# First attention: sixteen runs written out in place of an engine loop of three rounds

## The diff under test

The function `runs`, which calls an engine's body for each run, now calls it sixteen times with the run's number as a constant. The bodies themselves, the semaphores, the tiles and the other engines' loops stay as they are.

```diff
     def runs(eng, body):
 
 
-        body(0, 0, 0, 0)
-        with eng.Fori(0, RUNS // 4 - 1) as i:
-            for k in (1, 2, 3, 4):
-                body(i * 4 + k, i + k // 4, k // 2 % 2, k % 2)
-        for n in range(RUNS - 3, RUNS):
+        for n in range(RUNS):
             body(n, n // 4, n // 2 % 2, n % 2)
```

## The program it belongs to

```python
q = _l2norm(q); k = _l2norm(k)              # (1, 8 heads, 4096, 32)
attn = jnp.einsum('bhsd,bhtd->bhst', q, k) * temperature[None]
attn = jax.nn.softmax(attn, axis=-1)
out = jnp.einsum('bhst,bhtd->bhsd', attn, v)
out = out.transpose(0, 2, 1, 3).reshape(b, c, h, w)
out = jnp.einsum('oc,bchw->bohw', w_proj, out)
...
x = x + _L0_conv_ref(_gn(x), ...)           # first layer
t = t + _L1_attn_ref(_ln_t(t), ...)         # second layer: attention with top 32
t = t + _L1_ffn_ref(_ln_t(t), ...)          # and a mixture of eight experts
```

## Baseline

| | before |
|---|---|
| median of three | 2922.34 us |
| the profiled execution's own time | 2923.43 us |
| its span in the trace | 2921.6 us |
| PE busy | 2667.5 us (91%) |
| ACT busy | 2139.6 us (73%) |
| DVE busy | 2334.0 us (80%) |
| exponentials of the first attention (ACT, L489, 1024 of them) | 1052.8 us, 1163 ns each |
| idle time of ACT just before them, through PE at L588 | 37.7 us |
| scores (PE, L588) | 571.7 us busy |
| weighted values (PE, L601) | 538.0 us busy |

### Profiler output for the unedited kernel

How to read it: one execution, slowest core, us unless ns; L and a number is a source line. 1 busy time by engine, 2 the same in 40 slices (tenths; PEclk the granted TensorE clock), 3 DMA queues, 4 the chain that set the end, 5 groups by cost and what they waited for, 6 DMA issues and landing times. The chain is left out here.

```text
span 2921.6 us, 70982 instructions
## 1 busy us (share of the span) xinstructions
PE 2667.5 (91%) x24258; PEld 1843.1 (63%) x24258; DVE 2334.0 (80%) x4825; ACT 2139.6 (73%) x3183; POOL 955.2 (33%) x875
## 2 busy tenths in 40 slices
PE   5879999999999999978889999999999958999998
PEld 2343333333333334435578988989889857999998
DVE  6848888888889898866767777777777736999997
ACT  1269999999999999961067767777677745777775
POOL 1300000000000000000034544545445456999997
PEclk9999999999999999989999999999999978999999
DMA  2279101010101010013000000000000016777775
GB/s 108 81 217 324 50 2 31 3 31 2 31 2 31 2 31 2 2 54 117 26 10 25 23 25 23 26 24 22 24 24 26 22 50 200 223 221 220 226 226 130
DMA packets 169351, 212.95 MB, mean 73 GB/s; under 512 B 15872, under 2 KB 153472, under 8 KB 167040
## 3 DMA queue, kind: packets, MB, share of 16 engines
q1 hardware_dynamic: 154560, 190.32, 21.4%
q0 software_dynamic: 14528, 19.40, 3.2%
HBM read 133.49 MB, written 76.19 MB: 72 GB/s over the span
## 5 line engine op out<-in xcount | busy, mean ns | idle before, releaser
L489 ACT ACTIVATE big<-ps,big 128x1024 f32<-128x1024 f32 x1024 | 1052.8, 1163 | 38.9 <-PE ps L588 37.7
L588 PE MATMUL ps<-big 128*32 128x512 f16 x8192 | 571.7, 381 | 40.6 <-DVE big L520 17.3
L601 PE MATMUL ps<-big 128*32 128x512 f32 x4096 | 538.0, 595 | 46.2 <-ACT big L477 45.7
L588 PEld LDWEIGHTS ps<-big 128*32 128x32 f16 x8192 | 234.8, 97 | 527.9 <-issue 328.9
L544 DVE TENSOR_TENSOR big<-big 128x1024 f32<-128x1024 f32 x320 | 396.6, 1239 | 98.9 <-ACT big L489 78.6
L1029 POOL TENSOR_TENSOR w_parts<-extra,w_parts 128x512 fp32r<-128x512 f32 x256 | 328.7, 1289 | 442.0 <-ACT w_parts L1219 439.1
L546 DVE TENSOR_TENSOR big<-big 128x1024 f32<-128x1024 f32 x320 | 396.3, 1238 | 11.0
L453 POOL COPY big<-big 128x512 f32 (+1 forms) x16 | 22.4, 1401 | 1098.6 <-DVE big L527 1098.6
L1621 POOL TENSOR_TENSOR e_parts<-big,e_parts 128x512 fp32r<-128x512 f32 x228 | 306.8, 1827 | 29.7 <-ACT e_parts L1714 29.7
L1203 ACT ACTIVATE big<-ps 128x512 f32<-128x512 f32 x256 | 149.6, 596 | 213.4 <-PE ps L1086 178.4
L1084 PE MATMUL ps<-v_hi,w_parts 128*128 128x256 f32 x1024 | 305.8, 299 | 0.1
(11 more groups left out here) (202 smaller groups left out, 5919.9 us busy)
## 6 DMA issues: line engine op xcount, KB each, us to landing
big<-w_in SPq DMA_DIRECT2D x78, 1024.0 KB, 7.9
x_slots<-big SPq DMA_DIRECT2D x34, 1040.0 KB, 12.2
big<-qk_scr SPq DMA_DIRECT2D x64, 256.0 KB, 6.4
big<-x_slots SPq DMA_DIRECT2D x39, 260.0 KB, 2.8
qk_scr<-big SPq DMA_DIRECT2D x64, 128.0 KB, 1.9
big<-b_in SPq DMA_DIRECT2D x39, 128.0 KB, 8.1
big<-x_in SPq DMA_DIRECT2D x8, 512.0 KB, 8.4
big<-xT_in SPq DMA_DIRECT2D x4, 1024.0 KB, 10.7
```

The lines of the kernel that those rows point to most:

```text
L489: nc.scalar.activation(probs[:, g % RING_P, 2 * (u % 2):2 * (u % 2) + 2, :], ps[:, at:at + 2, :], ACT.Exp, bias=bound[hb]).then_inc(exp_do ...
L588: last = nc.tensor.matmul(ps[32 * j:32 * j + 32, at + a, :], kst[hb][:, P * k + 32 * j:P * k + 32 * j + 32], qst[hb][:, 2048 * half + 512 ...
L601: last = nc.tensor.matmul(ps[32 * j:32 * j + 32, PS_O, :], vh[hb][:, 4 * r + j, :], probs[:, g % RING_P, j, :], start=(r == 0), stop=(r == ...
```

## Timing with the edit

The edit hardly moved the run time (-0.25%).

The kernel after takes 2915.05 us (median of 12 runs, 2913.09 to 2916.94) against 2922.01 us before (12 runs); the ratio is 0.9975, with a 95% interval of 0.9966 to 0.9984. The profiled execution has a span of 2913.1 us.

The account below looks back on a forecast made before the run. ACT's exponentials were taken to bound the first attention (67.05 of 69.2 us a run); removing two branch passages, 3.66 + 3.72, together 7.4 us, gave 2922.3 - 7.4 = 2914.9 us, predicted as 2915 us, range 2911 to 2919.5 us.

Parts of the forecast that it names:

- The size of a branch: First attention, two passages from body's end to head: 72.86 - 69.20 = 3.66 and 72.93 - 69.21 = 3.72 us, together 7.4 us.
- PE's stop is what passes through to ACT: At the branch, first attention: ACT, bounding the stage, waits for PE's score matmuls; the time isn't made up later.
- The row relied on: ACT's timeline at the two branches: waits for PE's score matmuls of 1.60 and 1.94 us, then 2.02 and 1.58 us.
- straight code and constant targets do not change the rate: First attention: a run already written out takes 69.21 us, the same as a looped one, so the rate stays.
- The way to the other side: Straight code fetched while heads load stops PE at twelve passages: costs 37 us, ends at 2959 us; slower's chance 0.04.

## Review

### Why the prediction was right in its time and wrong in two of its steps

The main cause of the measured outcome is the branch back at the end of a loop round, twice on each of PE, ACT and DVE. A run is one head with one half of the queries; sixteen make up the stage, and twelve of them were in the loop. In the kernel before, the two runs in which the branch falls are 3.66 and 3.72 us longer than other runs; in the kernel after all runs have one length, and the stage from one mark (ACT's copy out of PSUM) to the same mark fourteen runs later is 976.40 - 969.02 = 7.38 us shorter. The forecast was 7.4 us and 2915 us; 2915.05 us was measured.

**The size of a branch, read as the difference between a run with it (72.9 us) and a run without it (69.2 us): right.** It held because the comparison was made within one trace, between looped runs, and because the heads' loads had been ruled out by a run that has them and no branch.

**That PE's stop is what passes through to ACT: right in the main, but not the whole.** With the loop put back on PE alone, two branches cost 6.55 us, and at the first PE stands still for 2.1 us, goes on for 23 matmuls, and stands still again for 1.0 us. But ACT and DVE have branches at the same place. With the loop on ACT alone two of them cost 1.50 us, on DVE alone 4.09 us, on both 3.75 us. One by one they come to 6.55 + 1.50 + 4.09 = 12.1 us, and all three together cost 7.38 us, only 0.83 us more than PE's alone: the stops of ACT and DVE mostly fall into time that PE's stop costs anyway. DVE stands still for 3.29 us in the kernel before too, yet the run behind takes 69.20 us; with DVE alone looped that run takes 71.44 us. With PE alone written out, which by the prediction's story would suffice, 3.75 us of branches stay, and the kernel takes 2921.43 us, no better than before (ratio 0.9998, 0.9988 to 1.0008); the rest of what it lacks against 2915.05 us is the change of rate told next. The row relied on was that ACT waits for PE's scores at the branch. PE's stop was the larger part, but that name doesn't tell whose branch it is: with the loop on ACT alone, ACT's 0.87 us at its own branch are put down to PE as well.

**That straight code and constant targets do not change the rate, since a looped and a written-out run both take 69.2 us: wrong.** They change it twice, in opposite directions. DVE with targets from the loop's register takes 0.27 us longer up to the fold of each run (19.39 against 19.12 us for the first part of a run); PE written out makes the rest of the run 0.28 us longer (50.10 against 49.82 us). Over twelve looped runs each is about 3.3 us, nearly half of what was gained, and they cancel. The sum still came out because the length of a run, on which it rests, held the net of the two; that they are of one size is luck, and the forecast had no reason for it. With PE alone looped a run takes 68.91 us, with DVE alone looped 69.48 us. Branches and rates together make 969.02 + 6.55 - 12 x 0.30 = 971.97 us of the fourteen runs with PE looped, and 971.88 us was measured; with DVE looped 969.02 + 4.09 + 12 x 0.27 = 976.35 us, and 976.34 us was measured. The whole kernels' times, 2916.3 and 2921.6 us, lie 1.7 and 0.8 us below the same sums from 2915.05 us. Why PE's written-out code lengthens the rest of a run stays open. Equal lengths of two kinds of run were taken for equal parts; the column for PEld in the very same rows (24.4 against 28.9 us) said that they were not.

**The way to the other side, straight code that cannot be fetched fast enough while heads load: did not happen.** Runs with the heads' loads beside them (DMA share 0.15) take 69.22 us after the change, like all others.

**A branch as such, or the distance: the distance, as far as the runs go.** With thirty branches on PE over a few instructions each, a run took 69.19 us and the kernel 2914.26 us; two branches over four runs of code cost 6.55 us. With PE alone looped, a packet of 16.4 KB on PE's instruction queue stands before the end of each of PE's stops, 1.3 to 1.9 us earlier; without the loop these packets come over 10 us apart and PE doesn't stop. The Trainium skill, in "Runtime: NRT & Kernel Launch", section "Instruction fetch mechanics", says that instructions are brought in ahead in sequence, and that a taken branch whose target lies outside what is held forces a fetch before the engine can go on. The trace agrees with that: no cost to be seen near, 3.2 to 3.4 us far on PE. What was not tested is a far branch without the loop's other work, such as its register.

### What to carry to other kernels

Read the price of a loop's branch from the one round boundary against an ordinary passage in the same trace, and multiply by the rounds less one: 3.7 us here, for code of four runs on three engines. When several engines branch at the same place, one stop can hide another, so that writing out only the engine which the wait names gives less than the whole: here 2921.43 us instead of 2915.05 us. And do not take equal lengths as proof of equal behaviour: compare the parts of a run and the busy columns too, since two changes of rate can cancel. Here a run is 0.3 us shorter with PE looped and 0.27 us longer with DVE looped, so what to write out is a question for each engine.

### What the runs showed of the hardware that was not expected

With PE written out, with constant targets, the part of a run that holds exponentials only takes 50.10 us, with PE in a loop 49.82 us; the busy time of the same 624 weight loads is 21.57 against 17.91 us. In the loop, where DVE's wait targets come from a register, a pair of additions takes about 0.09 us more than written out (2.61 against 2.52 us).

Of the kernels whose stretches around a branch are shown here, only the one before, in which all three engines branch, has a lower granted clock there. The kernel before: 2.10 us without a matmul, and then a stretch at 0.50, which is the lower level of 1.2 GHz.

```profile
520.40:522.50 2.10, 0.00 (x0) 0.00 (x0) 1.94 (x3) 1.18 (x2) 0.00 (x0) 1.00 0.02 4
524.00:525.50 1.50, 1.15 (x11) 0.18 (x4) 1.39 (x2) 0.30 (x1) 0.00 (x0) 0.50 0.00 0
```

With PE alone looped, PE stands still for 2.08 us, goes on, stands another 0.96 us, and the granted clock stays at the full 2.4 GHz:

```profile
524.00:525.50 1.50, 1.50 (x21) 0.96 (x24) 0.00 (x1) 1.15 (x2) 0.00 (x0) 1.00 0.00 0
```

So PE's 6.55 us does not come from the clock. Of the 7.38 us before, only 7.38 - 6.55 = 0.83 us is left, if PE's stops cost the same there, for the clock and for the stops of ACT and DVE together; these were not separated.
